# Causal and band masks, gates in the token rows, and pads on two queues in a two-layer attention and expert kernel

### Which function is being tuned?

```python
x = x + 0.5 * L0_ffn(layernorm(x))      # 16 sequences x 256 tokens x 128, float32
x = x + L0_attn(layernorm(x))                  # causal, 16 heads of 8, ALiBi slopes
x = x + 0.5 * L0_ffn(layernorm(x))
x = x + 0.5 * L1_ffn(layernorm(x))
x = x + L1_attn(layernorm(x))                  # band: 32 keys before, 31 after
x = x + 0.5 * L1_ffn(layernorm(x))

def L0_ffn(x):   # full attention, residual, then the one best of 8 experts
    x = x + softmax(q @ k.T / sqrt(8)) @ v @ wo + bo
    hn2 = layernorm(x); e = argmax(hn2 @ gate_w + gate_b)
    return x + relu(hn2 @ w1[e] + b1[e]) @ w2[e] + b2[e]

def L0_attn(x):
    scores = q @ k.T * scale - slope * (k_pos - q_pos)
    scores = where(k_pos > q_pos, lowest, scores)
    return softmax(scores) @ v @ W_o.T

def L1_ffn(x):   # two best of 8 experts with their softmax weights as gates, and 8 shared ones
    routed = sum_k gate[k] * (silu(x @ w1[e_k]) * (x @ w3[e_k])) @ w2[e_k]
    return 0.5 * shared(x) / 8 + 0.5 * routed
```

### What does the change do?

Masks of the causal scores in the pass that finds each query's maximum: the mask is added by VectorE over both query tiles, and TensorE's mask matmuls and the split third piece go.

```diff
-            self.first_pieces[1:] = [(1, 0, P, P), (1, P, P, 2 * P)]
+            self.first_pieces[1:] = [(1, 0, 2 * P, P)]
...
-                if kind.causal:
-                    for h in range(2):
-                        nc.tensor.matmul(first_ps[:, h, 2 * P:3 * P], c.idb[:, :], c.after[:, :], start=True, stop=False)
...
                     for qt in range(2):
-                        at = kind.first_at[qt]
-                        if kind.causal and qt == 0:
-                            for h in range(2):
-                                nc.vector.tensor_tensor_reduce(masked[:, h, :], first_ps[:, h, 0:P], c.after[:, :], 1.0,
-                                                               -BIG, ALU.add, ALU.max, m[:, 0, h, u:u + 1])
-                        else:
-                            ins = nc.vector.reduce_max(m[:, qt, :, u], first_ps[:, :, at:at + kind.keys[qt][1]], AX)
+                        at, count = kind.first_at[qt], kind.keys[qt][1]
+                        for h in range(2):
+                            ins = nc.vector.tensor_tensor_reduce(
+                                masked[:, h, at:at + count], first_ps[:, h, at:at + count], c.steps[:, P * (1 - qt):2 * P],
+                                1.0, -BIG, ALU.add, ALU.max, m[:, qt, h, u:u + 1])
...
+    steps = np.concatenate([np.zeros((P, P)), causal], axis=1)
```

```diff
                 for low in range(2):
                     for h in range(2):
                         rows, to = slice(HALF * h, HALF * h + HALF), slice(HALF * low, HALF * low + HALF)
...
+                            out, opening = second_ps[to, h, 0:kind.width], c.sides[rows, low, :]
+                        nc.tensor.matmul(out, c.idb[rows, rows], opening, start=True, stop=False)
...
-                if kind.band:
-                    masks(kind, second_ps, MASK_AT[kind.name][1])
+                if not kind.full:
+                    quarters(kind)
```

```diff
-            gates = c.gates[:, bass.ds(b * 2, 2), :]
+            gates = self.rows[:, r, :, :, D + 1]
+            dve.wait_ge(self.named.sem, self.named.after(b))
...
-                    nc.vector.tensor_copy(y[:, (i - shared) % 4, :], y_ps[i % 2]).then_inc(y_taken.sem, 1)
+                    out = y[:, (i - shared) % 4, :]
+                    if layer:
+                        gate = x_in[:, i % TURN, D + 1:D + 2]
+                        nc.vector.tensor_scalar(out, y_ps[i % 2], gate, None, ALU.mult).then_inc(y_taken.sem, 1)
+                    else:
+                        nc.vector.tensor_copy(out, y_ps[i % 2]).then_inc(y_taken.sem, 1)
...
-                for t in range(2):
-                    xt = c.X[:, bass.ds(b * 2 + t, 1), :].rearrange("p a d -> p (a d)")
-                    gate = c.gates[:, bass.ds(b * 2 + t, 1), k:k + 1].rearrange("p a d -> p (a d)")
-                    ins = nc.vector.scalar_tensor_tensor(xt, self.y[:, r, k, t, :], gate, xt, ALU.mult, ALU.add)
-                ch.step(ins)
+                ch.step(nc.vector.tensor_tensor(x, self.y[:, r, k, :, :], x, ALU.add))
...
-                    for tile in range(2):
-                        x = c.X[:, 2 * b + tile, :]
-                        ins = nc.vector.scalar_tensor_tensor(x, y[:, r, k, tile, :], c.gates[:, 2 * b + tile, k:k + 1],
-                                                             x, ALU.mult, ALU.add)
+                    ins = nc.vector.tensor_tensor(x, y[:, r, k, :, :], x, ALU.add)
```

```diff
-    def pad(self, nc, sp, t):
+    def pad(self, nc, eng, engine, t, experts):
...
-        for e in range(EXPERTS):
-            sp.dma_start(self.c.rows[bass.ds(rows[e], P), :], t["pads"][e * P:(e + 1) * P, :]).then_inc(
-                self.padded.sem, 16)
-
-    def settle(self, sp):
-
-        sp.wait_ge(self.padded.sem, self.padded.after(0))
+        for e in experts:
+            eng.dma_start(self.c.rows[bass.ds(rows[e], P), :], t["pads"][e * P:(e + 1) * P, :]).then_inc(
+                self.c.padded[e], 16)
...
-            blocks_of.pad(nc, sp, t)
-            blocks_of.settle(sp)
+            blocks_of.pad(nc, sp, mybir.EngineType.SP, t, range(0, EXPERTS, 2))
...
+            blocks_of.pad(nc, act, mybir.EngineType.Activation, t, range(1, EXPERTS, 2))
...
+                    if b - shared < E:
+
+                        sp.wait_ge(c.padded[b - shared], 16)
```

```diff
-        floor, pads, over_partitions((np.arange(TILES) * P).astype(f32), np.arange(72).astype(f32))], axis=1)
+        floor, pads, over_partitions(np.concatenate([[-1], np.arange(1, TILES) * P]).astype(f32), np.arange(72).astype(f32))], axis=1)
```

More of the change, by code:

```diff
@@ L149, in allocate @@
     c.token = sb("token", [P, TILES, 2, ROW - D], I32)
-    c.gates = sb("gates", [P, TILES, 2], F32)
     c.bc = sb("bc", [P, CONSTS], F32)
@@ L160, in allocate @@
     c.mask = sb("mask", [P, MASKS], BF16)
-    c.after = sb("after", [P, P], BF16)
+    c.steps = sb("steps", [P, 2 * P], BF16)
     c.halves = sb("halves", [P, 2, P], BF16)
+    c.sides = sb("sides", [P, 2, 320], BF16)
     c.mhalf = sb("mhalf", [P, 4], F32)
@@ L280, in load_behind @@
     if i == 5:
-        sp.dma_start(c.after[:, :].bitcast(U16), t["after"]).then_inc(c.biases, 16)
+        sp.dma_start(c.steps[:, :].bitcast(U16), t["steps"]).then_inc(c.biases, 16)
         sp.dma_start(c.halves[:, :, :].bitcast(U16), t["halves"]).then_inc(c.biases, 16)
+        sp.dma_start(c.sides[:, :, :].bitcast(U16), t["sides"]).then_inc(c.biases, 16)
         sp.dma_start(c.pick[:, :].bitcast(U16), t["pick"]).then_inc(c.biases, 16)
@@ L745, in __init__ @@
         self.padrow_ready = ph.count("padrow_ready", 1)
-        self.padded = ph.count("padded", 16 * E)
+        c.padded = [ph.nc.alloc_semaphore(f"padded{e}_{ph.n}") for e in range(E)]
     def fill(self, nc, dve):
@@ L782, in fill @@
         table.end()
-    def pad(self, nc, sp, t):
-        sp.wait_ge(self.padrow_ready.sem, self.padrow_ready.after(0))
+    def pad(self, nc, eng, engine, t, experts):
+        eng.wait_ge(self.padrow_ready.sem, self.padrow_ready.after(0))
         _, rows = nc.values_load_multi_w_load_instructions(
-            self.c.padrow[0:1, 0:EXPERTS], engines=[mybir.EngineType.SP], min_val=0, max_val=SPARE - P,
+            self.c.padrow[0:1, 0:EXPERTS], engines=[engine], min_val=0, max_val=SPARE - P,
             skip_runtime_bounds_check_because="a region's last free slot lies before the spare blocks")
-        for e in range(EXPERTS):
-            sp.dma_start(self.c.rows[bass.ds(rows[e], P), :], t["pads"][e * P:(e + 1) * P, :]).then_inc(
-                self.padded.sem, 16)
-    def settle(self, sp):
-        sp.wait_ge(self.padded.sem, self.padded.after(0))
+        for e in experts:
+            eng.dma_start(self.c.rows[bass.ds(rows[e], P), :], t["pads"][e * P:(e + 1) * P, :]).then_inc(
+                self.c.padded[e], 16)
 class Run:
@@ L830, in attention_phase @@
         prob = ph.sb("prob", [P, 4, 2, 512])
-        masked = ph.sb("masked", [P, 2, P], BF16)
+        masked = ph.sb("masked", [P, 2, 3 * P], BF16)
         oT = ph.sb("oT", [P, GROUPS, SEQ])
@@ L1270, in _, with quarters @@
             reader = {}
-            def quarters():
+            def quarters(kind):
                 for low in range(2):
@@ L1276, in quarters @@
                         rows, to = slice(HALF * h, HALF * h + HALF), slice(HALF * low, HALF * low + HALF)
-                        out = second_ps[to, h, :].rearrange("p (b q) -> p b q", b=2)[:, :, 0:P]
-                        nc.tensor.matmul(out, c.idb[rows, rows], spread(c.halves[rows, low, :], 2, 1), start=True,
-                                         stop=False)
+                        if kind.causal:
+                            out = second_ps[to, h, :].rearrange("p (b q) -> p b q", b=2)[:, :, 0:P]
+                            opening = spread(c.halves[rows, low, :], 2, 1)
+                        else:
+                            out, opening = second_ps[to, h, 0:kind.width], c.sides[rows, low, :]
+                        nc.tensor.matmul(out, c.idb[rows, rows], opening, start=True, stop=False)
             def masks(kind, ps, at):
@@ L1302, in first @@
                         ins = nc.tensor.matmul(first_ps[:, h, at:at + count], c.q[half, r, u, qt * P:(qt + 1) * P],
-                                               c.k[half, r, u, lo:lo + count], start=kind.full, stop=kind.full or at + count == kind.first_width)
+                                               c.k[half, r, u, lo:lo + count], start=not kind.band, stop=not kind.band or at + count == kind.first_width)
                 ins.then_inc(first_done.sem, 1)
@@ L1314, in second @@
                     pe.wait_ge(exp_done.sem, exp_done.after(g, u))
-                if kind.causal:
-                    quarters()
-                if kind.band:
-                    masks(kind, second_ps, MASK_AT[kind.name][1])
+                if not kind.full:
+                    quarters(kind)
                 for kt, lo, count, at in kind.second_pieces:
@@ L1617, in moe_phase @@
```

(14 more changed lines are left out.)

### What did one profiled run look like?

How to read it: one execution, slowest core, us unless ns; L and a number is a source line. 1 busy time by engine, 2 the same in 40 slices (tenths; PEclk the granted TensorE clock), 3 DMA queues, 4 the chain that set the end, 5 groups by cost and what they waited for, 6 DMA issues and landing times. The chain is left out here.

```text
span 2140.6 us, 53252 instructions
## 1 busy us (share of the span) xinstructions
PE 1779.0 (83%) x19256; PEld 1345.2 (63%) x19256; DVE 1329.4 (62%) x4271; ACT 1063.3 (50%) x1898; POOL 814.7 (38%) x1124
## 2 busy tenths in 40 slices
PE   2788875948999888887788979995899995999994
PEld 1354544934666545444787869993355553999994
DVE  4799963226777689885327944444588886234445
ACT  1577762414666677775335634441355553234441
POOL 4455522433232345542345733332245544003331
PEclk7899997968999999998899989997799997999997
DMA  6455521233444434330224311113344431101114
GB/s 142 105 134 130 127 61 45 64 87 98 122 107 112 103 92 111 110 105 13 60 56 125 97 53 49 49 49 93 95 120 125 126 95 48 34 21 50 50 49 137
DMA packets 215881, 184.69 MB, mean 86 GB/s; under 512 B 25393, under 2 KB 190513, under 8 KB 215610
## 3 DMA queue, kind: packets, MB, share of 16 engines
q1 hardware_dynamic: 193144, 148.56, 27.4%
q0 software_dynamic: 13184, 27.42, 4.0%
q10 hardware_dynamic: 9298, 5.31, 0.8%
HBM read 98.71 MB, written 84.62 MB: 86 GB/s over the span
## 5 line engine op out<-in xcount | busy, mean ns | idle before, releaser
L1003 ACT ACTIVATE prob<-ps 128x1024 f32<-128x1024 f32 (+2 forms) x512 | 454.5, 888 | 314.3 <-PE ps L1322 311.6
L1144 DVE TENSOR_REDUCE m<-ps 128x4 f32<-128x1024 f32 (+1 forms) x384 | 416.9, 1086 | 126.8 <-PE ps L1302 123.4
L1726 POOL DMA_INDIRECT outs<-y,x_in x220 | 210.8, 958 | 497.2 <-DVE y L1671 496.6
L1758 PE MATMUL ps<-xT,ws 128*128 128x128 f32 x2896 | 362.6, 277 | 0.8 <-ACT ws L1700 0.8
L1758 PEld LDWEIGHTS ps<-xT,ws 128*128 128x128 f32 x2896 | 350.8, 194 | 3.4 <-issue 1.1
L1653 DVE TENSOR_TENSOR hidT<-sg,ps 128x512 f32<-128x512 f32 x174 | 119.5, 687 | 290.5 <-ACT sg L1680 290.5
L1774 PE MATMUL ps<-w,hidT 128*128 (+1 forms) x2016 | 266.6, 275 | 1.2 <-DVE hidT L1653 1.2
L1340 PE MATMUL ps<-prob,v 128*32 128x256 f32 (+4 forms) x4608 | 248.1, 335 | 0.4
L1774 PEld LDWEIGHTS ps<-w,hidT 128*128 128x128 f32 x2016 | 245.0, 192 | 1.7 <-issue 1.6
L1302 PE MATMUL ps<-k,q 48*128 48x256 bf16 (+2 forms) x2304 | 191.8, 256 | 58.8 <-DVE m L1144 48.7
L1680 ACT ACTIVATE sg<-ps 128x512 f32<-128x512 f32 x174 | 103.9, 597 | 273.6 <-PE ps L1758 273.6
(11 more groups left out here) (300 smaller groups left out, 3123.2 us busy)
## 6 DMA issues: line engine op xcount, KB each, us to landing
parts<-part SPq DMA_DIRECT2D x128, 192.0 KB
q<-parts SPq DMA_DIRECT2D x128, 192.0 KB, 3.5
k<-parts SPq DMA_DIRECT2D x128, 192.0 KB, 4.4
parts<-part SPq DMA_DIRECT2D x128, 128.0 KB
x_in<-rows SPq DMA_DIRECT2D x220, 66.0 KB, 1.9
parts<-part SPq DMA_DIRECT2D x128, 64.0 KB
w<-in_w SPq DMA_DIRECT2D x16, 384.0 KB, 3.6
w<-in_w SPq DMA_DIRECT2D x16, 256.0 KB, 5.2
```

Source lines behind the costliest of these rows:

```text
L1003: nc.scalar.activation(prob[:, unit % 4, :, 0:width], second_ps[:, :, 0:width], ACT.Exp, scale=SCALE).then_inc(exp_done.sem, 1)
L1144: ins = nc.vector.reduce_max(m[:, :, :, u], first_ps[:, :, 0:kind.first_width].rearrange("p h (t k) -> p t h k", t=2), AX)
L1726: nc.gpsimd.indirect_dma_start(out=c.outs[:, :], out_offset=bass.IndirectOffsetOnAxis(ap=x_in[:, i % TURN, D:D + 1].bitcast(I32), axis=0), ...
L1758: ins = nc.tensor.matmul(up[w][:, f * P:(f + 1) * P], weights[:, f * P:(f + 1) * P], xT[:, (i + 1) % 4, :], start=bool(layer), stop=bool(l ...
```

### How fast was the old version?

| | us |
|---|---|
| median of 3 runs | 2149.62 (2144.97 to 2149.75) |
| the profiled execution's own time | 2142.42 |
| its span in the profile | 2140.6 |
| PE (TensorE) busy | 1779.0 (83%) |
| DVE (VectorE) busy | 1329.4 (62%) |
| ACT (ScalarE) busy | 1063.3 (50%) |
| POOL (GpSimd) busy | 814.7 (38%) |
| 560 to 600 us (causal attention): PE, DVE busy of 40 | 38.30, 30.55 |
| 1600 to 1640 us (band attention): PE, DVE busy of 40 | 38.33, 34.23 |
| 1960 to 2000 us (experts, layer 1): PE, DVE busy of 40 | 40.00, 18.16 |

### What happened to the run time?

Faster: a run takes 1.5% less time than it did.

The changed kernel takes 2115.16 us (median of 4 runs, 2111.23 to 2117.52), against 2147.3 us for the kernel before on the same chip (median of 4, 2143.64 to 2149.75). The ratio is 0.985, with a 95% interval of 0.9824 to 0.9875: faster by 32 us. The forecast of 2110 us was 5 us too low, and the time lies inside the range. The two profiled executions show 24.9 us of it: that of before took 2142.42 us, less than any of those four, and that of after 2117.52 us, the longest of its four.

A forecast was written before the change was run, and what follows sets the result against it. Causal units were taken as paced by a loop between VectorE and TensorE, not TensorE's load. Causal 16, band 9, final phase 4 and routing ends 11 sum to 40 us: 2149.6 to 2110 us, range 2086 to 2134.

The forecast's parts named there:

- Causal attention: Causal attention units: each gains some 0.15 us net over 128 units, about 19 us, counted as 16 us after other work.
- VectorE's longer chain: Causal units: two masked maxima of 256 columns take about 0.77 us in place of the 0.69 us reduction.
- Band attention: Band attention: quarter-size masks save perhaps 0.06 us a unit, gated add falls 1.25 to about 0.85 us a sequence; about 9 us.
- Ends of routing: End of routing phases: pads on two queues without a wait let the barrier follow VectorE; four ends give 11 us.
- The reading given for 2.8 us: Routing end: last pad issued about 1250.3 us, VectorE finished 1249.0, next load 1253.10; barrier about 2.8 us sooner.
- The final phase: Final phase: the same lighter adds sixteen times at its end, with ScalarE's issue of loads the next limit; 4 us.
- Multiplying by the gate in the expert phase: Expert phase: multiplying by the gate where the copy was costs nothing, since TensorE is full there.
- The way to the other side: Causal units: wide masked maxima spaced 0.6 us lose 0.26 us each, 33 us in all, giving 2159 us; chance slower 0.07.

### Why was the prediction nearly right in sum and wrong in a step?

The forecast was 40 us in four terms; 32 us were measured, and the two profiled executions show 25 of them. The main causes of the gain are two. First, the pads: with them issued by one engine and waited for again, the four gaps between the filled table and the first block load took 18.6 us in place of 7.6, and the kernel took 0.9897 of the time before in place of 0.985, some 10 us. Second, band attention: 12.5 us of its 285.0 went, and 1.1 us of its drain. That the sum came near the forecast is partly luck: two terms were far too high and one too low, and some 7 us of the gain in the medians lie in no stage of the two traces.

- **Causal attention, forecast 16 us: wrong.** This is the step that failed. The step multiplied the gain of a unit without other work between its maxima, 0.15 us, by 128 units and took off a little for such work. The unit was forecast well (1.79 to 1.64 us). But a steady sequence of eight units fell only from 15.41 to 14.94 us, since three of its eight intervals grew. In two of them VectorE is never idle and sets the pace, so its own longer chain of maxima counts in full and TensorE's shorter part not at all: with one ordinary maximum in place of the masked pair they fell back from 2.26 to 2.16 us and from 1.85 to 1.75. In the third TensorE waits for ScalarE's exponential and then has other work. That leaves 0.47 us a sequence, 7.5 us over all 16. Then a second loop showed itself: the row of maxima is sent behind six stores in SyncE's queue, and at the quicker pace it comes late in some sequences. TensorE waited for it 3.4 to 5.5 us in the causal stage of each of the five traces with the new first pass and SyncE sending the row, and 0.7 and 1.3 us in the two with the old one. With ScalarE sending it those waits vanished, although that engine's delay cost more. From the fourth sequence on, where the clock is at its higher level, the stage is about 2 us shorter with the change (197.5 to 199.8 us in four traces against 200.5 and 201.2 in two). In the first three sequences the time hangs on when TensorE's granted clock rises to 2.4 GHz, 27 to 50 us into the stage, and that moved the stage by up to 7 us between traces. With the part put back alone the kernel took 2118.7 us on another chip, 0.9861 of the time before in place of 0.985.
- **VectorE's longer chain, forecast +0.08 us a unit: right in kind, and small.** With an ordinary reduction in place of the masked pair a sequence took 14.60 us against 14.93: 0.07 to 0.10 us in each of four intervals, and nothing in the other four.
- **Band attention, forecast 9 us: too low.** The price of the add, 0.4 us a sequence, was right: 0.37 us. The masks were priced at 0.06 us a unit where TensorE paces; measured were 0.10 to 0.13 us in four of the eight intervals, 0.47 us a sequence. Over 16 sequences the forecast's own two prices make 14 us, and 9 were counted without a working, which left under 3 us for the masks. That is the term that was mis-sized: with the old masks put back alone the stage and its drain took 6.2 us more. The two savings lie in different intervals and add up: each part put back alone gave its own share (17.67 and 17.57 us a sequence, against 17.20 with both and 18.04 with neither). Of the 12.5 us, 2.6 lie in the first three sequences, which also depend on the clock.
- **Ends of routing, forecast 11 us: right in sum.** 10.7 us came, of which 1.1 us were given back at the start of the first layer 1 expert phase. It was not 2.8 us each time: 4.1 and 3.5 us in layer 0, where the table is short and the pads stood out further behind it, and 1.9 and 1.3 us in layer 1. The reading given for 2.8 us, the last pad's issue against VectorE's end, shows only 1.3 us in layer 1; the rest is the landing, which was waited for too. How the gain divides between the second queue and the wait that was dropped is not shown.
- **The final phase, forecast 4 us: wrong.** VectorE's busy time there fell from 18.6 to 13.6 us, and the phase from 22.9 to 22.5 us. The DMA engines were 80% busy at 236 GB/s in both kernels, and the loads' issue alone spans 17 to 18 us. The chain that ended last ran through VectorE before, but the next limit stood right behind it: VectorE's gain became idle time.
- **Multiplying by the gate in the expert phase, forecast free: right.** With the plain copy put back the two phases of layer 1 were 0.2 and 0.6 us shorter, out of 207 and 295 us, and the second varies by more than that between kernels with the multiply.
- **The way to the other side**, masked maxima spaced at 0.6 us, did not happen: they are spaced at 0.35 us.

The Trainium skill, TensorE: Matmul & The Clock Gate, Part 3, says that matmuls at different tile positions run concurrently in the same array. The trace agrees in kind: four 64 x 64 matmuls of 320 columns held TensorE for 0.27 us, two of 128 x 128 for 0.38 us. The Trainium skill, Perfetto Trace Analysis, "DMA Optimizations", says that balancing DMAs over the engines that can issue them may help when generating the descriptors is the bottleneck. Both sides of that are seen here: pads on two queues, together with the wait that was dropped, gained about 10 us where ScalarE had nothing else to do, and the row of maxima moved to ScalarE gained nothing where that engine had exponentials to start.

### What carries over to other kernels?

In a pipeline of units, price a shorter unit by all intervals of a sequence and not by the clean one: where the engine whose part grows sets the pace, the change costs. Look also for the loop that is next: here a small DMA behind six stores in its queue could stand a store issue of about 4.2 us in the kernel with the old first pass (4.6 us of issue made a wait of 0.4) and of 3.7 us in the changed one (3.9 us made a wait of 0.1), and that issue takes 3.0 to 4.8 us. Where two engines' savings act in different intervals of a sequence, as in band attention, add them. Waits at a barrier were the surest gain here: look whether the first user in the next phase can wait in place of all. And compare stages at the same granted clock.

### What did the runs show of the hardware that was not expected?

- A masked maximum from PSUM is cheap when repeated: those of 128 columns start 0.21 or 0.22 us apart, those of 256 columns 0.35 us apart, though one lasts 0.29 or 0.42 us. The pair over 2 x 256 spans 0.77 us, nearly the 0.69 us of one plain reduction over 512.
- Six stores of operand parts took SyncE 3.0 us to issue in some sequences and up to 4.8 us in others of the same kernel, so a DMA behind them moves by nearly 2 us without any change in the code.
- A DMA issued by ScalarE right after the copy that it sends delayed ScalarE's next work by enough to lengthen every steady causal sequence by 0.77 us, though its issue row is 0.52 us: the wait for the copy to end comes on top.
- The same three sequences of the causal stage, with the same number of TensorE and VectorE instructions, took 50.6 us at a mean granted clock of 0.77 and 57.4 us at 0.60. The moment at which the clock stays at 2.4 GHz lay 27 to 50 us into the stage over the eight traces.
